# Query and key scales in PSUM for the rotary tables of a six-layer local-attention kernel

## The chip, the cores and the metric

The kernel runs on one core of one Trainium2 chip. The metric is the time of one execution on the device in microseconds. The core has five engines that run their own instruction queues side by side and meet only at semaphores: TensorE (PE, matrix products), VectorE (DVE), ScalarE (ACT), GpSimd (POOL) and SyncE (SP), which here issues the loads and stores. SBUF is the working memory, PSUM the smaller memory in which PE leaves its results.

## The reference

Two blocks work on `x` of shape 8 x 256 x 128 (eight sequences): first a linear attention and a mixture of experts, then a thresholded self-attention and a stack of six local-attention layers with a feed-forward part. The change touches only the stack. What matters of it:

```python
for i in range(6):
    x = attn_layer(shift_tokens(x), Wqkv[i], q_scale[i], k_scale[i], Wo[i]) + x
    x = ffn_layer(shift_tokens(x), ...) + x

def attn_layer(x, Wqkv, qs, ksc, Wo):        # 16 heads of 64
    q, k, v = ...                            # split of x @ Wqkv
    q = l2norm(q) * qs
    k = l2norm(k) * ksc
    q = q * cos * scale + rotate_half(q) * sin * scale
    k = k * cos * inv + rotate_half(k) * sin * inv
    return local_attention(q, k, v) ... @ Wo # windows of 32
```

`qs` and `ksc` are 64 numbers each, other ones in every layer.

## The kernel before

The stack is worked off in 48 units, `u = 8 l + b`, for layer `l` and sequence `b`. Each engine has its own program, in which a unit is a generator, `late(u)`; `interleave` starts a new unit every 32 slots, and tables of slots (`PE_AT`, `ACT_AT`, `DVE_AT`, `POOL_AT`, `SP_AT`) say in which slot each step of a unit stands in its engine's queue. So several units are under way at once, and the order in each queue is fixed when the program is written. A unit has two chunks `c` of 128 rows.

The steps around the change, for one chunk:

- PE projects with the weights in three products per bank (L688 to L690); ACT copies the banks into `raw` (L1024), 128 x 2048 for queries and keys together.
- POOL multiplies `raw` by the cosine table (L1688, two products of 128 x 1024, into `rt`); DVE multiplies the half-swapped `raw` by the sine table (L1497, two products, into `t2`, which the trace calls `t`); POOL adds the two (L1697).
- ACT squares `raw`, DVE sums the squares by head (L1484, L1486), and DVE scales `rt` by the inverse norm (L1503, a copy of 32 columns from SBUF into PSUM, then L1505). PE transposes it (L711), ACT copies it to `qT` (L1052) and `kT` (L1058), and PE makes the scores (L733).
- Further down the unit come softmax (L1517 to L1527), PE's product with the values (L763), the output product (L843), the residual add on DVE (`z_mid`, L1565), ACT's shifted copy `xf` (L882, L883), the means for the layer norm (PE L848, L852), `hn` on DVE (L1576, L1579, L1580), the feed-forward products (L777 to L779, L865) and the second residual add (`z_out`, L1587).

The tables are small: 2 chunks x 2 (query, key) x 64 columns. The constant `rot` holds sine and cosine times the position scale. In each layer they have to be multiplied by that layer's `q_scale` and `k_scale`, which SP loads, spread over the 128 partitions, into the one SBUF buffer `gain` (L1777, in the unit with `b == 2` of the layer before, after both tables of that layer are made). `cos_table(l)` multiplies `const` by `gain` into `rot` in SBUF, since POOL reads it there (four products, L1458). It is called for layer `l + 1` behind `z_out` of the unit with `b == 2`, and so stands in DVE's queue between the second residual add of one unit and `hn` of the next. `sin_table(l)` writes into bank 3 of PSUM (four products, L1468); it is called in the first unit of layer `l`, just ahead of DVE's product with it. For layer 0 both are made at once, in unit 0.

Bank 3 belongs to DVE in the late part: 256 columns of sine table, 64 + 32 columns of norms and reciprocals; the other 160 of its 512 columns are free. PE's L688, the first product of a unit, takes a bank that `hn` of an older unit gives back, and so waits for L1580.

A small helper, `settle`, makes DVE wait for its own instruction before it goes on.

Of the kernel before, what the change touches and what calls it, by code (L numbers as in the profile page):

```python
# [19 lines left out]
TC = S // P  # L20
# [12 lines left out]
DEPTH, HEADS, DH, WIN = 6, 16, 64, 32  # L33
# [70 lines left out]
class Banks:  # L104


    def __init__(self, bufs):
        self.turn, self.at = [(buf, None) for buf in bufs], {}
# [14 lines left out]
class Own:  # L123
# [5 lines left out]
    def settle(self, instruction):  # L129
        self.n += 1  # L130
        instruction.then_inc(self.sem, 1)
        self.engine.wait_ge(self.sem, self.n)
# [92 lines left out]
class Kernel:  # L225


    def __init__(self, nc, ctx, a, out):
        self.nc, self.ctx, self.a, self.out = nc, ctx, a, out
        self.s = {n: ctx.enter_context(nc.semaphore("s_" + n)) for n in SIGNALS}  # L230
        self.used = 0
        self.banks = [ctx.enter_context(nc.psum_tensor(f"bank{k}", [P, 512], F32))[:, :] for k in range(4)]
        self.s_pair = ctx.enter_context(nc.psum_tensor("s_pair", [P, 1024], F32))
        self.o_pair = ctx.enter_context(nc.psum_tensor("o_pair", [P, 1024], F32))
        self.banks += [t[:, n * 512:(n + 1) * 512] for t in (self.s_pair, self.o_pair) for n in range(2)]
        sb = self.sb
        self.xT = sb("xT", [P, NT])
        self.zT = sb("zT", [P, NT])
        self.const = sb("const", [P, KEPT])
        self.ones_d = sb("ones_d", [P, P])  # L240
        self.eps_ln = sb("eps_ln", [P, 1])
        self.eps0 = sb("eps0", [P, 1])
        self.spread_b = sb("spread_b", [P, P], BF16)
        self.mask_b = sb("mask_b", [P, 2, 2 * WIN], BF16)
        self.cols = sb("cols", [P, NROWS])
        self.mod = [sb(f"mod{k}", [P, 6, B]) for k in range(2)]
        self.wqkv = [[sb(f"wqkv{n}_{part}", [P, 512], F32R) for part in ("hi", "lo")]
                     for n in range(WCHUNKS + 1)]
        self.wraw = [sb(f"wraw{k}", [P, 512]) for k in range(2)]
        self.wo = sb("wo", [P, INNER // P, D])  # L250
        self.w1 = [[sb(f"w1_{half}_{part}", [P, DI], F32R) for part in ("hi", "lo")] for half in range(2)]
        self.w2 = sb("w2", [P, len(DIC), D])
        self.rot = [sb(f"rot{k}", [P, TC, 2, DH]) for k in range(2)]
        self.rot_sin = self.banks[3][:, 0:TC * 2 * DH].rearrange("p (c n d) -> p c n d", c=TC, n=2)
        at = TC * 2 * DH
        self.rn_p = [self.banks[3][:, at + n * 2 * HEADS:at + (n + 1) * 2 * HEADS] for n in range(TC)]
        at += TC * 2 * HEADS
        self.rec_p = [self.banks[3][:, at + n * HEADS:at + (n + 1) * HEADS] for n in range(TC)]
        self.gain = sb("gain", [P, 2, DH])
        self.ident = self.const[:, 0:P]  # L260

# [4 lines left out]
    def sb(self, name, shape, dt=F32):  # L266
        self.size(shape, dt)
        return self.ctx.enter_context(self.nc.sbuf_tensor(name, shape, dt))
# [919 lines left out]
def dve_program(k):  # L1188
    dve, s = k.nc.vector, k.s
    own = Own(dve, s["own_dve"])  # L1190
    settle = own.settle
# [252 lines left out]
    def halves_of(table):  # L1444
        return table.rearrange("p (h d) -> p h d", h=2)

    def gain_of(l, n):
        dve.wait_ge(s[f"ld_gain{l % 2}"], 32 * (l // 2 + 1))
        return halves_of(k.gain[:, n, :])

    def cos_table(l):
        src = k.cst("rot").rearrange("p (c k d) -> p c k d", c=TC, k=4)
        if l >= 2:
            dve.wait_ge(s["rot_cos"], 2 * B * (l - 1))
        for n in range(2):
            g = gain_of(l, n)
            for c in range(TC):
                e = dve.tensor_tensor(halves_of(k.rot[l % 2][:, c, n, :]), halves_of(src[:, c, 2 * n, :]), g, ALU.mult)  # L1458
        e.then_inc(s["cos_table"], 1)

    def sin_table(l):
        src = k.cst("rot").rearrange("p (c k d) -> p c k d", c=TC, k=4)
        if l == 0 and k.rot_bank_freed:
            dve.wait_ge(*k.rot_bank_freed)
        for n in range(2):
            g = gain_of(l, n)
            for c in range(TC):
                e = dve.tensor_tensor(halves_of(k.rot_sin[:, c, n, :]), halves_of(src[:, c, 2 * n + 1, :]), g[:, ::-1, :],  # L1468
                                      ALU.mult)
        e.then_inc(s["tables"], 1)  # L1470

    def late(u):
# [69 lines left out]
        if u == 0:  # L1542
            cos_table(0)
# [45 lines left out]
        if b == 2 and l + 1 < DEPTH:  # L1589
            cos_table(l + 1)  # L1590
# [390 lines left out]
```

## Time and profile before

| | us |
|---|---|
| median of the runs | 1996.34 |
| lowest, highest of 3 | 1991.79, 1997.28 |
| profiled execution, its own time | 2005.21 |
| its span in the trace | 2003.9 |

| engine | busy us | share of the span | instructions |
|---|---|---|---|
| PE | 1882.2 | 94% | 34029 |
| DVE | 1601.2 | 80% | 2229 |
| ACT | 1597.2 | 80% | 2751 |
| POOL | 1070.1 | 53% | 523 |

The span runs from the first to the last instruction of the profiled execution. Busy is the time in which an engine has at least one instruction in hand. The late part, with the 48 units, fills the span from about 380 us on. A granted clock of 1.00 means TensorE's full 2.4 GHz, and a mean below 1 over a stretch means that a part of it ran at 1.2 GHz.

### The profile page before, as it was taken

The numbers are of one execution on the slowest core, as the hardware profiler recorded it, in microseconds if no ns is written. First come the engines' busy times: TensorE is split into PE (matmuls) and PEld (weight loads), VectorE is DVE, ScalarE is ACT, GpSimd is POOL, SyncE is SP. The second block draws the span as 40 slices with busy tenths as digits, with TensorE's granted clock in tenths as the row PEclk, the third lists the DMA queues.
The fourth block names the chain that finished last, engine by engine and source line by source line (L and its number), as shares of the span: only waits on it lengthen the run. The fifth ranks groups of instructions, "written<-read, shape, count | busy, mean of one in ns | idle before, by whom it ended". The sixth has DMA issues, their size and how long they took to land.

```text
span 2003.9 us, 77050 instructions
## 1 busy us (share of the span) xinstructions
PE 1882.2 (94%) x34029; PEld 1585.8 (79%) x34029; DVE 1601.2 (80%) x2229; ACT 1597.2 (80%) x2751; POOL 1070.1 (53%) x523
## 2 busy tenths in 40 slices
PE   6999999789998999999999999999999998999987
PEld 4888898667887878787888778887788887888865
DVE  4566665588988898989889798988897988888873
ACT  2678887668886988878898779887888887888864
POOL 4100000375767575676667666767565667666530
PEclk9999999889998999999999999999999999999998
DMA  6000000033343344333443433333333333433331
GB/s 173 12 7 5 5 9 4 2 102 95 96 113 97 99 114 117 93 110 89 118 114 94 116 97 105 110 109 100 110 101 107 103 96 107 112 105 95 100 89 41
DMA packets 120102, 173.89 MB, mean 87 GB/s; under 512 B 25591, under 2 KB 44634, under 8 KB 119770
## 3 DMA queue, kind: packets, MB, share of 16 engines
q1 hardware_dynamic: 119596, 168.92, 30.5%
q8 instruction: 269, 4.41, 0.9%
q14 instruction: 63, 0.52, 0.1%
q10 hardware_dynamic: 174, 0.05, 0.0%
HBM read 117.54 MB, written 51.38 MB: 84 GB/s over the span
## 4 chain that ended last, share of the span: by engine, by line
PE 63%; DVE 12%; POOL 10%; ACT 8%; issue 6%; DMA 0%; ACTq 0%; POOLq 0%; DVEq 0%; SPq 0%
PE o_pair L763 7%; PE bank L711 6%; POOL rt L1697 6%; PE bank L843 5%; PE s_pair L733 5%; PE bank L688 5%; PE bank L690 4%; PE bank L689 4%; PE bank L615 4%; PE bank L745 3%; POOL rt L1688 3%; DVE bank L1484 3%; DVE t L1497 2%; PE bank L865 2%; PE bank L777 1%
## 5 line engine op out<-in xcount | busy, mean ns | idle before, releaser
L1697 POOL TENSOR_TENSOR rt<-rt,t 128x2048 f32<-128x2048 f32 x96 | 439.7, 4580 | 181.1 <-DVE t L1497 177.5
L1688 POOL TENSOR_TENSOR rt<-raw,rot 128x1024 f32<-128x1024 f32 x192 | 455.9, 2374 | 37.1 <-ACT raw L1024 13.3
L688 PE MATMUL bank<-wqkv_hi,xs 128*128 128x512 f32 x576 | 262.4, 456 | 13.8 <-ACT vn L1041 7.5
L1024 ACT ACTIVATE raw<-bank 128x512 f32<-128x512 f32 x384 | 223.9, 595 | 38.5 <-PE bank L690 25.5
L1505 DVE TENSOR_TENSOR rt<-rt,bank 128x2048 f32<-128x2048 f32 x96 | 219.6, 2288 | 28.4 <-POOL rt L1697 26.3
L763 PEld LDWEIGHTS o_pair<-pT,v 64*64 64x64 f32 x12288 | 201.6, 138 | 48.0 <-issue 21.7
L690 PE MATMUL bank<-wqkv_hi,xs 128*128 128x512 f32 x576 | 234.0, 406 | 0.0
L689 PE MATMUL bank<-wqkv_lo,xs 128*128 128x512 f32 x576 | 233.6, 406 | 0.0
L763 PE MATMUL o_pair<-pT,v 64*64 64x32 f32 x12288 | 218.9, 223 | 13.7 <-issue 11.6
L711 PE MATMUL bank<-const,rt 128*128 128x128 f32 x1536 | 222.1, 284 | 7.1 <-DVE rt L1505 5.7
L1484 DVE TENSOR_REDUCE bank<-t 128x32 f32<-128x2048 f32 x96 | 219.5, 2286 | 11.0 <-ACT t L1032 8.0
L1497 DVE TENSOR_TENSOR t<-raw,bank 128x1024 f32<-128x1024 f32 x192 | 225.0, 1213 | 0.6
L1517 DVE TENSOR_REDUCE sm<-s_pair 128x16 f32<-128x1024 f32 x96 | 117.5, 1224 | 130.2 <-PE s_pair L733 130.1
L711 PEld LDWEIGHTS bank<-const,rt 128*128 128x128 f32 x1536 | 176.7, 144 | 30.6 <-issue 8.4
L1032 ACT ACTIVATE t<-raw 128x2048 f32<-128x2048 f32 x96 | 184.0, 1917 | 19.5 <-POOL rt L1697 17.6
L1058 ACT ACTIVATE kT<-bank 128x512 f32<-128x512 f32 x192 | 105.1, 596 | 97.4 <-PE bank L711 95.2
L1710 POOL TENSOR_TENSOR xs<-zT,xs 64x256 fp32r<-64x256 f32 x48 | 35.0, 729 | 275.0 <-ACT xs L883 274.7
L733 PEld LDWEIGHTS s_pair<-kT,qT 64*32 64x32 f32 x12288 | 135.5, 107 | 50.0 <-issue 50.0
L843 PE MATMUL bank<-oT,wo 128*128 128x256 f32 x768 | 173.7, 379 | 0.5 <-DVE hh L1534 0.5
L733 PE MATMUL s_pair<-kT,qT 64*32 64x64 f32 x12288 | 167.0, 227 | 3.5 <-issue 3.5
L843 PEld LDWEIGHTS bank<-oT,wo 128*128 128x128 f32 x768 | 145.4, 190 | 22.0 <-DVE hh L1534 0.7
L1656 POOL TENSOR_TENSOR e_hs<-e_h_b,e_hs 128x256 fp32r<-128x256 f32 x8 | 5.9, 733 | 275.0 <-ACT e_hs L963 275.0
(400 smaller groups left out, 4353.1 us busy)
## 6 DMA issues: line engine op xcount, KB each, us to landing
v<-v_rows SPq DMA_DIRECT2D x288, 256.0 KB, 4.5
v_rows<-vn SPq DMA_DIRECT2D x192, 256.0 KB, 2.6
v<-v_rows SPq DMA_DIRECT2D x96, 192.0 KB, 3.1
wraw<-in_L_ffn_Wqkv_dram SPq DMA_DIRECT2D x36, 256.0 KB, 3.0
wo<-in_L_ffn_Wo_dram SPq DMA_DIRECT2D x24, 128.0 KB
wraw<-in_L_ffn_W_in_dram SPq DMA_DIRECT2D x8, 256.0 KB, 2.6
w_out<-in_L_ffn_W_out_dram SPq DMA_DIRECT2D x8, 256.0 KB, 3.1
wraw<-in_L_ffn_W_dram SPq DMA_DIRECT2D x12, 170.5 KB, 2.3
```

The source lines that it names most:

```text
L688: pe.matmul(bank[:, :], hi, w[0][:, :], start=True, stop=False)
L689: pe.matmul(bank[:, :], hi, w[1][:, :], start=False, stop=False)
L690: return pe.matmul(bank[:, :], lo, w[0][:, :], start=False, stop=True)
L711: e = pe.transpose(bank[:, i * P:(i + 1) * P], k.rt_r[c][:, at:at + P], k.ident)
L733: e = pe.matmul(k.s_pair[WIN * g:WIN * (g + 1), at:at + 2 * WIN], qT[rows, hp, WIN * g:WIN * (g + 1)], k.kT[rows, hp, k0:k0 + 2 * WIN], st ...
L763: e = pe.matmul(k.o_pair[cols, at:at + WIN], k.v2_r[c][rows, g, hp * DH:(hp + 1) * DH], k.pT_r[c][rows, hp, WIN * g:WIN * (g + 1)], start= ...
L843: e = pe.matmul(bank[:, 0:S], k.wo[:, n, :], k.oT_r[u % 2][:, n, :], start=(n == 0), stop=(n == INNER // P - 1))
L1024: act.activation(k.raw_r[c][:, n * 512:(n + 1) * 512], k.one.at["qk", j][:, :], ACT.Copy)\
L1484: dve.tensor_reduce(k.rn_p[c], heads(k.t2[:, :]), AX.X, ALU.add).then_inc(s["sq_sum"], 1)
L1497: e = dve.tensor_tensor(pairs(k.t2[:, part]), pairs(k.raw_r[c][:, part])[:, :, ::-1, :], sinv, ALU.mult)
L1688: e = pool.tensor_tensor(heads(k.rt_r[c][:, part]), heads(k.raw_r[c][:, part]), cosv, ALU.mult)
L1697: pool.tensor_tensor(k.rt_r[c][:, :], k.rt_r[c][:, :], k.t2[:, :], ALU.add).then_inc(s["rot_add"], 1)
```

## The change

For layers 1 to 5, `cos_table(l)` first copies the scales, 128 x 128 numbers, from `gain` into 128 free columns of bank 3 in PSUM (`gain_p`), and DVE waits for the copy. Both tables of the layer then read the scales there. Layer 0 reads `gain` in SBUF as before. The wait for the load of `gain` stands ahead of the copy, once, and no longer ahead of the products.

```diff
         self.rec_p = [self.banks[3][:, at + n * HEADS:at + (n + 1) * HEADS] for n in range(TC)]
+        at += TC * HEADS
+        self.gain_p = self.banks[3][:, at:at + 2 * DH].rearrange("p (n d) -> p n d", n=2)
         self.gain = sb("gain", [P, 2, DH])
...
     def gain_of(l, n):
-        dve.wait_ge(s[f"ld_gain{l % 2}"], 32 * (l // 2 + 1))
+        if l:
+            return halves_of(k.gain_p[:, n, :])
+        dve.wait_ge(s["ld_gain0"], 32)
         return halves_of(k.gain[:, n, :])

     def cos_table(l):
         src = k.cst("rot").rearrange("p (c k d) -> p c k d", c=TC, k=4)
         if l >= 2:
             dve.wait_ge(s["rot_cos"], 2 * B * (l - 1))
+        if l:
+            dve.wait_ge(s[f"ld_gain{l % 2}"], 32 * (l // 2 + 1))
+            settle(dve.tensor_copy(k.gain_p[:, :, :], k.gain[:, :, :]))
         for n in range(2):
```

The listing of DVE's queue shows one place of each kind. The cosine table of layer 1, before: L1587 is `z_out` of unit 2, L1576 and L1579 make `hn`.

```order
784 L1587 SCALAR_TENSOR_TENSOR zT<-bank,cols,zT 128x256 [waits s_pe_w2]
785 L1458 TENSOR_TENSOR rot<-const,gain 128x64 [waits s_ld_gain1]
786 L1458 TENSOR_TENSOR rot<-const,gain 128x64
787 L1458 TENSOR_TENSOR rot<-const,gain 128x64 [waits s_ld_gain1]
788 L1458 TENSOR_TENSOR rot<-const,gain 128x64
789 L1576 SCALAR_TENSOR_TENSOR bank<-lnf,cols,bank 128x256 [waits s_ln_sd]
```

The same place in the changed kernel, whose line numbers are higher by up to seven.

```order
784 L1594 SCALAR_TENSOR_TENSOR zT<-bank,cols,zT 128x256 [waits s_pe_w2]
785 L1461 COPY bank<-gain 128x128 [waits s_ld_gain1]
786 L1465 TENSOR_TENSOR rot<-const,bank 128x64 [waits s_own_dve]
787 L1465 TENSOR_TENSOR rot<-const,bank 128x64 x3
788 L1583 SCALAR_TENSOR_TENSOR bank<-lnf,cols,bank 128x256 [waits s_ln_sd]
```

One instruction is new, the copy, and the first product waits for it; the neighbours are the same. The sine table of layer 1, before, between the scaling of `rt` (L1505) and the products with the sine table (L1497), with `z_mid` (L1565) behind them:

```order
834 L1505 TENSOR_TENSOR rt<-rt,bank 128x2048 [waits s_rot_add,s_own_dve]
835 L1468 TENSOR_TENSOR bank<-const,gain 128x64 [waits s_ld_gain1]
836 L1468 TENSOR_TENSOR bank<-const,gain 128x64
837 L1468 TENSOR_TENSOR bank<-const,gain 128x64 [waits s_ld_gain1]
838 L1468 TENSOR_TENSOR bank<-const,gain 128x64
839 L1497 TENSOR_TENSOR t<-raw,bank 128x1024 [waits s_tables,s_raw]
840 L1497 TENSOR_TENSOR t<-raw,bank 128x1024
841 L1565 TENSOR_TENSOR zT<-zT,bank 128x256 [waits s_pe_wo]
```

And in the changed kernel:

```order
833 L1512 TENSOR_TENSOR rt<-rt,bank 128x2048 [waits s_rot_add,s_own_dve]
834 L1475 TENSOR_TENSOR bank<-const,bank 128x64 x4
835 L1504 TENSOR_TENSOR t<-raw,bank 128x1024 [waits s_tables,s_raw]
836 L1504 TENSOR_TENSOR t<-raw,bank 128x1024
837 L1572 TENSOR_TENSOR zT<-zT,bank 128x256 [waits s_pe_wo]
```

The four products now have one input in SBUF and one in PSUM, and wait for nothing; nothing else moved.

## Rows read from the trace of the kernel before

**Rows 1.** Busy us of each engine in a stretch; x, instructions; then PEclk, DMA, GB/s.
```profile
540.00:571.00 31.00, 30.91 (x646) 25.70 (x646) 27.91 (x32) 27.56 (x46) 20.11 (x9) 1.00 0.30 83
```
**Rows 2.** Instructions that read `gain`: ns min/median/max, first and last start.
```profile
L1458 DVE TENSOR_TENSOR rot<-const,gain x24: 209/213/1782, 381.1 to 1628.4; 128x64 f32<-128x64 f32 x24
L1468 DVE TENSOR_TENSOR bank<-const,gain x24: 219/224/2392, 381.6 to 1683.8; 128x64 f32<-128x64 f32 x24
```
**Rows 3.** Groups of instructions of DVE by shape: xcount, busy us, mean ns, idle before.
```profile
L1587 DVE SCALAR_TENSOR_TENSOR zT<-bank,cols,zT 128x256 f32<-128x256 f32 x48 | 22.8, 475 | 7.1 <-PE bank L865 7.1
L1468 DVE TENSOR_TENSOR bank<-const,gain 128x64 f32<-128x64 f32 x24 | 22.2, 989 | 0.0
...
L1458 DVE TENSOR_TENSOR rot<-const,gain 128x64 f32<-128x64 f32 x24 | 11.5, 536 | 0.0
...
L1594 DVE SCALAR_TENSOR_TENSOR zT<-zT,mod,xT 128x256 f32<-128x256 f32 x8 | 3.5, 481 | 0.1
```
**Rows 4.** Chain of work at layer 1's sine table: start us, us, what.
```profile
633.78 4.12 DVE bank L1468 x4
...
638.00 2.35 DVE t L1497 x2
640.35 0.34 DVE zT L1565
...
641.14 0.42 ACT xf L883
```
**Rows 5.** Timeline of POOL there: start, us, instruction, [idle before, releaser].
```profile
632.88 4.79 POOL L1688 TENSOR_TENSOR rt<-raw,rot 128x1024 f32<-128x1024 f32 x2
640.49 4.53 POOL L1697 TENSOR_TENSOR rt<-rt,t 128x2048 f32<-128x2048 f32 x1 [2.83 <-DVE t L1497]
```
**Rows 6.** Timeline of PE there.
```profile
641.70 1.19 PE L848 MATMUL bank<-xf,ones_d 128*128 128x256 f32 x2 [3.58 <-ACT xf L883]
642.82 1.18 PE L733 MATMUL s_pair<-kT,qT 64*32 64x64 f32 x64
```
**Rows 7.** Timeline of ACT there.
```profile
641.58 1.09 ACT L1052 ACTIVATE qT<-bank 128x512 f32<-128x512 f32 x2
```
**Rows 8.** Timeline of DVE: cosine tables of layer 0 and of layer 1.
```profile
381.11 0.62 DVE L1458 TENSOR_TENSOR rot<-const,gain 128x64 f32<-128x64 f32 x4
...
579.04 2.19 DVE L1458 TENSOR_TENSOR rot<-const,gain 128x64 f32<-128x64 f32 x4
```
**Rows 9.** Timeline of POOL at layer 1's cosine table.
```profile
575.90 4.84 POOL L1688 TENSOR_TENSOR rt<-raw,rot 128x1024 f32<-128x1024 f32 x2
```
**Rows 10.** Timeline of PE there.
```profile
582.72 0.50 PE L688 MATMUL bank<-wqkv_hi,xs 128*128 128x512 f32 x1 [1.79 <-DVE hn L1580]
```
**Rows 11.** Single lines of DVE: ns min/median/max of one instruction.
```profile
L1503 DVE COPY bank<-rn x96: 179/182/187, 394.6 to 1933.1; 128x32 f32<-128x32 f32 x96
...
L1497 DVE TENSOR_TENSOR t<-raw,bank x192: 1208/1212/1222, 382.4 to 1921.5; 128x1024 f32<-128x1024 f32 x192
...
L1397 DVE TENSOR_SCALAR e_small<-e_small x8: 168/168/716, 109.6 to 393.1; 128x2 f32<-128x2 f32 x8
```
**Rows 12.** Stretches of 14 us behind the sine tables: layers 1, 2, all five.
```profile
634.00:648.00 14.00, 10.42 (x167) 8.30 (x167) 13.41 (x15) 6.09 (x13) 9.96 (x5) 0.76 0.31 77
897.00:911.00 14.00, 10.42 (x172) 8.57 (x171) 13.76 (x16) 6.82 (x14) 10.52 (x5) 0.88 0.33 82
...
sum 70.00, PE 51.48 PEld 41.98 DVE 68.41 ACT 32.76 POOL 52.18; mean PE 10.30 PEld 8.40 DVE 13.68 ACT 6.55 POOL 10.44
```
**Rows 13.** Stretches of 14 us at the cosine tables: layers 2, 3, 5, all five.
```profile
843.00:857.00 14.00, 12.37 (x245) 10.21 (x238) 11.79 (x15) 11.51 (x19) 5.93 (x2) 1.00 0.44 128
1102.00:1116.00 14.00, 11.22 (x162) 9.13 (x154) 8.55 (x13) 8.43 (x16) 6.05 (x2) 0.76 0.43 127
...
1626.00:1640.00 14.00, 12.07 (x208) 10.08 (x201) 10.34 (x16) 10.12 (x17) 6.69 (x2) 0.88 0.51 143
sum 70.00, PE 59.95 PEld 49.47 DVE 54.25 ACT 52.65 POOL 31.81; mean PE 11.99 PEld 9.89 DVE 10.85 ACT 10.53 POOL 6.36
```

## Prediction, made before the changed kernel had run

> **What bounds the kernel now.** I read the windows first. In an ordinary stretch of the late part, TensorE (PE) is busy for 30.91 of 31.00 us at a granted clock of 1.00, its upper level of 2.4 GHz; VectorE (DVE) is busy for 27.91 us and GpSimd (POOL) for 20.11 [rows 1]. PE is the bound there, so a time is won only where PE now stands still or runs at the lower level. The diff touches two places of layers 1 to 5 and none of the matmuls, so the next thing read was what those two places cost PE.
>
> Next, the instructions that read `gain`. A cosine-table product (L1458) has a median of 213 ns but a longest of 1782, a sine-table product (L1468) 224 ns and 2392 [rows 2]. By the groups with their means, the 24 cosine products take 24 x 536 = 12.9 us where 24 x 213 = 5.1 would do, and the 24 sine products 24 x 989 = 23.7 us where 24 x 224 = 5.4 would do [rows 2, 3]. So 7.8 us and 18.3 us are stall. Layer 0's four cosine products, at 381 us, take 0.62 us together [rows 8]; the surplus belongs to the five later layers: 1.55 us a cosine table and 3.7 us a sine table.
>
> What holds them? At the sine table of layer 1, four products run from 633.70 to 637.90 [rows 4], while POOL's two L1688 products run from 632.88 to 637.67 [rows 5]; at the cosine table, the four take 2.19 us from 579.04, and POOL's two L1688, 4.84 us from 575.90, end at 580.74 [rows 8, 9]. In both places DVE gets free when POOL's instruction ends. The products have two tensor inputs in SBUF (`const` and `gain`). L1497, with one input in SBUF and one in PSUM, takes 1208 to 1222 ns in 192 cases [rows 11], though POOL is busy for two thirds of the time [rows 1]: never held. In the listing, the first and third product of each table before carry the wait on `ld_gain`; a late load is not the cause, for the third cosine product carries that wait too and is short (the four together are one long and three of 213 ns).
>
> The rule of the Trainium skill for this stands on SBUF — State Buffer, section Who interferes with whom: a VectorE instruction with two SBUF inputs and a GpSimd one that reads SBUF exclude each other for a whole instruction, and one SBUF input outside the two-port modes doesn't contend. By that rule the whole surplus goes; the rows above say the same without it.
>
> **The change, part by part.** (1) *The four sine products, layers 1 to 5.* They read `gain_p` in PSUM and `const` in SBUF, the operand kinds of L1497, so I take 4 x 0.135 + 0.1 = about 0.6 us in place of 4.2. Who waits now: the chain goes L1468 (4.12), L1497 (2.35), L1565 (the residual add), ScalarE's (ACT) L883 at 641.14 [rows 4], PE's L848 at 641.70 after 3.58 us without work, so PE was free at 638.12 [rows 6]. Over the five layers the windows behind the sine tables hold 51.48 us of PE in 70.00, a gap of 18.52 us, or 3.6 and more each [rows 12]; that is the size of the stall. With DVE 3.6 us earlier, L848 could start at 638.1, just when PE is free. What is late next is the L733 behind it: it starts at 642.82, and the ACT copies of `qT` that it reads run from 641.58 to 642.67, right behind L883 [rows 4, 6, 7]. Moved by 3.6 they end at 639.1, while PE would be at it by 638.7 (L848 without the low clock, some 0.6 us). So about 0.5 us of gap stays per layer: 18.5 - 2.5 = **16.0 us won**.
>
> (2) *The clock behind those gaps.* In the five windows the granted clock is 0.76 once and 0.88 four times, against 1.00 in the ordinary stretch [rows 1, 12]; the last three of the five read 0.88 like the second; the engine had stood still just before. Missing are 14 x 0.24 = 3.4 us and 14 x 0.12 = 1.7 us four times, 10.1 us; 0.7 of the first lies in the gap itself. **9.4 us won**, if no low stretch comes in its place; half of it as the lower bound.
>
> (3) *The four cosine products.* 1.55 us of stall leave DVE at each. Behind them stand L1576, L1579 and L1580 (`hn`) and then L1497. PE's L688 starts at 582.72 after 1.79 us without work, released by L1580 [rows 10]. The five windows behind the cosine tables hold 59.95 us of PE in 70.00, so 10 us of gap, each of 1.6 to 2.8 [rows 13]. Every gap is longer than the stall.
>
> (4) *The copy.* One 128x128 `tensor_copy` from SBUF to PSUM per layer, with a wait of DVE on itself behind it. Its nearest row is L1503, the same kind of copy with 32 columns: 182 ns [rows 11]. The slope from table product to L1497 is (1212 - 224) / (1024 - 64) = 1.03 ns a column, so 182 + 96 x 1.03 = 0.28 us, and with the wait 0.32. It lies before the cosine products on the very path of (3): 5 x (1.55 - 0.32) = **6.1 us won** there. Bounds: 0.18 us if it were as short as L1503, and 0.28 + 1.55 if POOL holds it. Against that stands that L1503 spans only 179 to 187 ns in 96 cases, with POOL busy two thirds of the time. An SBUF-to-SBUF `tensor_scalar` of two columns (L1397) goes from 168 to 716 ns [rows 11], so single-input instructions can be held as well, but no case shows it with PSUM as output.
>
> (5) *The clock behind the cosine gaps.* Two of these five windows show it, 0.76 in layer 3's and 0.88 in layer 5's [rows 13]. With 1.23 us off, the second gap falls from 1.93 to 0.7 us, and I count its 1.7 us as **won**; the first falls only from 2.78 to 1.55, and I leave its 3.4 us.
>
> (6) *Reading from PSUM.* No row has the new operands at 64 columns. The nearest pair: L1587, with one input in PSUM, takes 475 ns, and L1594 with both tensors in SBUF 481, same size [rows 3]. I price it at nothing. VectorE: DVE Perf Modes of the Trainium skill, section The TRN2 errata, speaks against this: its table gives a PSUM source 120 fixed cycles and an SBUF source 58, so 62 cycles or 0.065 us a product. By that the eight products of a layer would cost 0.5 us more, 2.6 us in all; the pair of rows doesn't show it.
>
> (7) *Waits and queues.* The wait on `ld_gain` moves from the products to the copy at the same place, so nobody is queued behind it who was not. The sine table loses its waits. SyncE's reload of `gain` still waits for both tables of the layer before. Nothing is moved on PE, ACT, POOL or SyncE.
>
> Sum: 16.0 + 9.4 + 6.1 + 1.7 = 33.2 us off the profiled execution's 2005.2, so 1972. The runs' median is 1996.34, 0.44% less than the profiled one; the same 33.2 off gives 1963.1. The own range of this case: least 15.0 + 4.7 + 5.0 = 24.7 (clock half won), most 18.5 + 9.4 + 6.8 + 5.0 = 39.7, so 1957 to 1972.
>
> **The rivals.** *A, the gaps close but the clock doesn't follow.* The low stretches could open elsewhere. For it: layer 2's cosine window has a gap of 1.6 us and a clock of 1.00, layer 5's one of 1.9 and 0.88 [rows 13], so gaps that stay may well get a low stretch that they don't have now. Against: the ordinary stretch keeps 1.00. Won: 16.0 + 6.1 = 22, so 1974.
>
> *B, part of it is given back at the next meeting.* POOL at the sine table wins only the 2.83 us that it waited, not 3.6 [rows 5], since its own two products end at 637.67; if PE's later waits hang on POOL (L1697, then the split of the next weights, L1623 and L1624), each sine table gives 2.8, and the cosine gain is lost in POOL's chain: 14 us won, 1982. Against: DVE's next use of that sum is L1505, behind the whole softmax, about 0.4 us after POOL would be done.
>
> *C, the copy is held.* If the copy of 128 columns reads through the shared way as L1397 seems to, it takes 1.8 us in place of the first cosine product; (3) and (5) turn into -5 x 0.32: 16.0 + 9.4 - 1.6 = 23.8, so 1972.5. VectorE: DVE Perf Modes, section Why PSUM operands drop a tier, says that the two-port mode of such a copy is barred when PSUM is involved, which is against this rival.
>
> *D, slower: the hold doesn't depend on where the scales lie.* If POOL holds any short DVE instruction that reads `const`, the change does not do what it says: stalls stay, and each copy adds 0.32 us at least and a second hold of up to 2.4 at most, 5 x 0.32 = 1.6 to 5 x 2.4 = 12 us. Time: 1998 to 2008. It decides from the point where one SBUF input is enough to be held. L1497's narrow spread is the evidence against it.
>
> **How the numbers follow.** The forecast has 0.56, A 0.19, B 0.10, C 0.07, D 0.04; 0.04 is left for what I don't see. Predicted is 1963. The range reaches from the forecast's lower end, with 2 us for the measurement's spread, over A and C, to B with the same 2: 1955 to 1984. A measurement of this kernel tells 0.3% (6 us) from no change. The forecast, A, B and C all lie beyond it on the fast side: 0.92 faster. D and the rest are split: 0.04 the same, 0.04 slower.
>
> **What would show it.** Right: no table product above 0.23 us in layers 1 to 5; the copy at 0.27 to 0.30 us; PE's gap before L848 at the layer's start under 0.6 us and the clock of those windows at 1.00; the gap before L688 behind the cosine table down by 1.2 us. For C, a copy of 1.5 us or more. For A, short gaps and as much low clock as before. For B, POOL waits at L1697 that shrink while PE's gaps before L852 or L745 grow. For D, the products still end with POOL's L1688. The prediction is wrong above all if (1) holds and the total moves less than 20 us: then what PE won was owed to a wait further on that I took for slack.

## The result, and the profile after

The changed kernel was measured four times, each time beside the kernel before: first on its own, then once in each of the three sets in which the experiments ran (one of these, e7_w1_later, was meant as another kernel; its part below tells why it is the same). Each set has its own runs of the kernel before, and a difference below is taken within one set.

| measured | changed, median us | before, median us | difference | ratio, 95% interval |
|---|---|---|---|---|
| first | 1967.63 | 1994.46 | -26.8 | 0.9866 [0.9842, 0.9890] |
| e4_changed | 1962.12 | 1997.00 | -34.9 | 0.9843 [0.9813, 0.9872] |
| e7_w1_later | 1956.86 | 1994.70 | -37.8 | 0.9819 [0.9796, 0.9842] |
| e9_changed_again | 1958.95 | 1995.68 | -36.7 | 0.9831 [0.9805, 0.9857] |

The kernel is faster by 27 to 38 us; 33.2 was predicted, and 1963 us as the time. The forecast lies inside the four measurements. The two profiled executions, 2005.2 and 1964.4 us, lie 40.8 apart: the one of before is slower than each of its timed runs (1984.1 to 2005.03 us in all sets), and its mean granted clock, 0.970, is at the low end of theirs (0.968 to 0.980).

The instructions that the diff touches, in the profile after (one row for each line; ns min/median/max, first and last start us), to be read against [rows 2]:

```profile
L1461 DVE COPY bank<-gain x5: 282/282/283, 578.9 to 1590.5; 128x128 f32<-128x128 f32 x5
L1465 DVE TENSOR_TENSOR rot<-const,bank x20: 214/215/221, 579.2 to 1591.2; 128x64 f32<-128x64 f32 x20
L1475 DVE TENSOR_TENSOR bank<-const,bank x20: 222/222/223, 629.6 to 1641.8; 128x64 f32<-128x64 f32 x20
```

No product of layers 1 to 5 is held any more, out of 40: the longest was 2392 ns and is 223. The copy takes 0.28 us each time. Beside POOL's instructions it looks like this; first DVE, then POOL, in order of time, at layer 1's cosine table:

```profile
578.86 0.28 DVE L1461 COPY bank<-gain 128x128 f32<-128x128 f32 x1
579.18 0.61 DVE L1465 TENSOR_TENSOR rot<-const,bank 128x64 f32<-128x64 f32 x4
579.71 0.48 DVE L1583 SCALAR_TENSOR_TENSOR bank<-lnf,cols,bank 128x256 f32<-128x256 f32 x1
```
```profile
575.73 4.85 POOL L1695 TENSOR_TENSOR rt<-raw,rot 128x1024 f32<-128x1024 f32 x2
```

POOL works until 580.58, and both the copy and the four products end before that; in [rows 8] the products ended when POOL did. At the sine table, DVE, POOL and PE:

```profile
629.58 0.62 DVE L1475 TENSOR_TENSOR bank<-const,bank 128x64 f32<-128x64 f32 x4
630.30 2.35 DVE L1504 TENSOR_TENSOR t<-raw,bank 128x1024 f32<-128x1024 f32 x2
632.57 0.41 DVE L1572 TENSOR_TENSOR zT<-zT,bank 128x256 f32<-128x256 f32 x1
```
```profile
629.05 4.82 POOL L1695 TENSOR_TENSOR rt<-raw,rot 128x1024 f32<-128x1024 f32 x2
633.95 4.59 POOL L1704 TENSOR_TENSOR rt<-rt,t 128x2048 f32<-128x2048 f32 x1
```
```profile
633.14 0.86 PE L735 MATMUL s_pair<-kT,qT 64*32 64x64 f32 x64
634.01 0.67 PE L850 MATMUL bank<-xf,ones_d 128*128 128x256 f32 x2
634.61 0.86 PE L735 MATMUL s_pair<-kT,qT 64*32 64x64 f32 x64
```

PE goes from one row to the next without a pause, where 3.58 us stood in [rows 6], and POOL's addition starts right behind its own products. The stretches of 14 us behind the five sine tables, to be read against [rows 12] (busy us of PE, its weight loads, DVE, ACT, POOL; then the clock):

```profile
630.00:644.00 14.00, 13.99 (x346) 11.09 (x347) 13.61 (x17) 11.49 (x20) 13.61 (x7) 1.00 0.36 89
...
sum 70.00, PE 69.95 PEld 55.18 DVE 68.02 ACT 57.40 POOL 68.03; mean PE 13.99 PEld 11.04 DVE 13.60 ACT 11.48 POOL 13.61
```

PE's gap there was 18.5 us and is nothing; the clock is 1.00 in all five. The stretches at the cosine tables, against [rows 13]; layers 1, 3 and 5:

```profile
579.00:593.00 14.00, 13.32 (x262) 11.02 (x257) 11.72 (x17) 12.45 (x21) 6.16 (x2) 1.00 0.42 127
...
1083.00:1097.00 14.00, 11.26 (x142) 9.22 (x134) 8.41 (x14) 9.38 (x16) 5.75 (x2) 0.88 0.41 122
...
1591.00:1605.00 14.00, 12.89 (x242) 11.01 (x240) 11.31 (x15) 12.34 (x21) 5.82 (x2) 1.00 0.44 122
sum 70.00, PE 64.37 PEld 53.55 DVE 54.92 ACT 59.32 POOL 29.48; mean PE 12.87 PEld 10.71 DVE 10.98 ACT 11.86 POOL 5.90
```

PE has 64.37 us instead of 59.95, so 4.4 us of gap went; almost none of it in layer 3, whose 11.22 are now 11.26.

### The profile page after: what moved, and what is told of

It is laid out like the page before. It is cut to its first block, busy times and chain, and to the rows that moved or that the text cites. A ratio compares the mean times of both kernels' runs of the same rounds, so it can differ in the third digit from the quotient of the medians.

```text
span 1963.1 us, 77055 instructions
## 1 busy us (share of the span) xinstructions
PE 1860.7 (95%) x34029; PEld 1563.9 (80%) x34029; DVE 1577.5 (80%) x2234; ACT 1595.7 (81%) x2751; POOL 1071.2 (55%) x523
## 4 chain that ended last, share of the span: by engine, by line
PE 65%; POOL 11%; DVE 10%; ACT 8%; issue 6%; DMA 0%; ACTq 0%; POOLq 0%; SPq 0%; DVEq 0%
PE o_pair L765 7%; PE bank L713 6%; POOL rt L1704 6%; PE bank L845 6%; PE s_pair L735 5%; PE bank L690 5%; PE bank L692 4%; PE bank L691 4%; PE bank L617 4%; POOL rt L1695 3%; PE bank L747 3%; DVE bank L1491 3%; PE bank L867 2%; DVE t L1504 2%; PE bank L779 2%
## 5 line engine op out<-in xcount | busy, mean ns | idle before, releaser
L1704 POOL TENSOR_TENSOR rt<-rt,t 128x2048 f32<-128x2048 f32 x96 | 440.1, 4584 | 154.3 <-DVE t L1504 149.9
L690 PE MATMUL bank<-wqkv_hi,xs 128*128 128x512 f32 x576 | 256.3, 445 | 14.2 <-ACT vn L1043 8.7
L765 PEld LDWEIGHTS o_pair<-pT,v 64*64 64x64 f32 x12288 | 195.3, 135 | 45.5 <-issue 20.3
L692 PE MATMUL bank<-wqkv_hi,xs 128*128 128x512 f32 x576 | 230.0, 399 | 0.0
L691 PE MATMUL bank<-wqkv_lo,xs 128*128 128x512 f32 x576 | 229.1, 398 | 0.0
L713 PE MATMUL bank<-const,rt 128*128 128x128 f32 x1536 | 217.1, 279 | 7.2 <-DVE rt L1512 5.7
L765 PE MATMUL o_pair<-pT,v 64*64 64x32 f32 x12288 | 212.4, 221 | 11.8 <-issue 10.0
L713 PEld LDWEIGHTS bank<-const,rt 128*128 128x128 f32 x1536 | 172.5, 141 | 30.2 <-issue 7.7
L1717 POOL TENSOR_TENSOR xs<-zT,xs 64x256 fp32r<-64x256 f32 x48 | 35.1, 732 | 261.9 <-ACT xs L885 261.6
L735 PEld LDWEIGHTS s_pair<-kT,qT 64*32 64x32 f32 x12288 | 134.4, 106 | 49.9 <-issue 49.7
L735 PE MATMUL s_pair<-kT,qT 64*32 64x64 f32 x12288 | 165.8, 225 | 4.0 <-issue 4.0
```

The source lines that it names most:

```text
L690: pe.matmul(bank[:, :], hi, w[0][:, :], start=True, stop=False)
L691: pe.matmul(bank[:, :], hi, w[1][:, :], start=False, stop=False)
L692: return pe.matmul(bank[:, :], lo, w[0][:, :], start=False, stop=True)
L713: e = pe.transpose(bank[:, i * P:(i + 1) * P], k.rt_r[c][:, at:at + P], k.ident)
L735: e = pe.matmul(k.s_pair[WIN * g:WIN * (g + 1), at:at + 2 * WIN], qT[rows, hp, WIN * g:WIN * (g + 1)], k.kT[rows, hp, k0:k0 + 2 * WIN], st ...
L765: e = pe.matmul(k.o_pair[cols, at:at + WIN], k.v2_r[c][rows, g, hp * DH:(hp + 1) * DH], k.pT_r[c][rows, hp, WIN * g:WIN * (g + 1)], start= ...
```

## The experiments

**Each part alone.** The first set had the changed kernel once more, each half alone, and the same copy to another place.

> The changed kernel once more, in five rounds, so that the parts can be set against it. The four runs of it so far have a median of 1967.6 us against 1994.5 before, 26.8 less; the two profiled executions differ by 40.8. Theory: the 26.8 is the gaps of TensorE, which the traces put at 23.6 us less over the layers, and only some 3 us of clock; then this gives 0.985 to 0.989 again, and an execution with more half-clock stretches is longer by half their length. Rival: the profiled pair is the typical one, clock and gaps together, then 0.980.

Measured: 1962.12 us, ratio 0.9843. That is just outside the 0.985 to 0.989 that I expected: the first measurement, 0.9866, was at the weak end. The rival's 0.980 isn't reached either.

e1_sine_only leaves the copy in place and lets `cos_table` read SBUF:

```diff
     def cos_table(l):
...
-            g = gain_of(l, n)
+            g = halves_of(k.gain[:, n, :]) if l else gain_of(l, n)
```

> Only the sine tables read the scales in PSUM; the copy stays and the cosine tables read SBUF as before. Theory: the sine part won the larger share. Its gaps were 18.5 us in five layers and are gone, and the cosine stall of 1.55 us per layer stays with the copy (0.32) ahead of it: 26.8 less some 6 to 8, so about 19 us under before, ratio 0.990. TensorE's gap before L850 at a layer's start under 0.5 us, the one before L690 behind the cosine table 1.5 to 2.8 us. Rival, the gain needs both since the time is given back at the next meeting: under 13 us, ratio above 0.9935.

Measured: 1968.17 us, ratio 0.9862 [0.9829, 0.9894], 28.8 us under before and 6.1 over the changed kernel of this set. That is more than the 19 expected: I had scaled the sine part down to the first, weak result. PE's waits (engine, line, what it waited for: us in all, times, longest):

```profile
PE bank L854 <- ACT pT L1074: 8.2, 5, 1.8
PE bank L690 <- DVE hn L1587: 6.0, 5, 1.8
PE bank L850 <- ACT xf L885: 3.5, 3, 1.5
```

The wait for `xf` is down from 21.5 us in before to 3.5, and the wait for `hn` behind the cosine table stays.

e2_cosine_only has the same edit in `sin_table` and not in `cos_table`.

> Only the cosine tables read the scales in PSUM; the sine tables read SBUF as before. Theory: 1.23 us per layer, 6 us in all, ratio 0.997, and the gap of 3.6 to 3.9 us before L850 stays with its clock. Rival, the cosine gain is lost in GpSimd's chain: ratio 1.000. Second rival, it brings clock along too: 0.994.

Measured: 1990.68 us, ratio 0.9972 [0.9952, 0.9991], 6.3 us under before, as the theory had it; both rivals' values, 1.000 and 0.994, lie outside the interval.

```profile
PE bank L850 <- ACT xf L885: 22.6, 8, 3.9
...
PE bank L690 <- DVE hn L1587: 1.8, 4, 0.5
```

The two waits have changed roles. 28.8 and 6.3 make 35.1, and the whole change gave 34.9 in the same set. Each part alone also carries the copy, 1.6 us by the prediction, so 36.7 would be the sum without counting it twice; with intervals of 4 to 7 us to either side of each figure the parts add up, and neither needs the other.

**The same copy to SBUF.** e3_sbuf_twin changes only where `gain_p` lies:

```diff
-        self.gain_p = self.banks[3][:, at:at + 2 * DH].rearrange("p (n d) -> p n d", n=2)
+        self.gain_p = sb("gain_twin", [P, 2, DH])
```

> The same copy and the same waits, but the copy goes to a second buffer in SBUF, from which both tables read. If the place of the scales is the cause, all stalls are back: products up to 1.8 us (cosine) and 2.4 us (sine), time as before or up to 0.3 x 5 = 1.6 us more, ratio 1.000 to 1.001. Rival, the copy and the waits that left the products did it: ratio 0.987 as changed. It also shows whether a 128-column copy from SBUF to SBUF is held: the theory of the dedicated way for one input says 0.2 to 0.3 us, the one that a copy within SBUF uses both ways says up to 1.8 us, in which case it takes the stall of the first cosine product on itself.

Measured: 1997.01 us, ratio 1.0008 [0.9989, 1.0027]: nothing is left of the gain. The copy and the waits that moved are worth nothing by themselves; the place of the scales is the cause. First DVE, then POOL, at layer 1's cosine table of this kernel:

```profile
578.30 1.79 DVE L1461 COPY gain_twin<-gain 128x128 f32<-128x128 f32 x1
580.13 0.63 DVE L1465 TENSOR_TENSOR rot<-const,gain_twin 128x64 f32<-128x64 f32 x4
```
```profile
575.17 4.84 POOL L1695 TENSOR_TENSOR rt<-raw,rot 128x1024 f32<-128x1024 f32 x2
```

The copy, one input, SBUF to SBUF, is held until POOL's product ends at 580.01; into PSUM the same copy took 0.28 us. It takes the stall on itself, and the products behind it run free. The sine products of this kernel, in the groups of instructions (count, busy us, mean ns), are held as in [rows 3]: 22.5 us in the 20 of layers 1 to 5, where [rows 3] has 22.2 us in 24 with layer 0's four short ones:

```profile
L1475 DVE TENSOR_TENSOR bank<-const,gain_twin 128x64 f32<-128x64 f32 x20 | 22.5, 1188 | 0.0
L1461 DVE COPY gain_twin<-gain 128x128 f32<-128x128 f32 x5 | 8.9, 1779 | 0.0
```

So the prediction's rival C was a real mechanism, for a copy whose output lies in SBUF. It agrees with the Trainium skill: SBUF — State Buffer, section Who interferes with whom, lists `copy` among the instructions that can enter a two-port mode and then exclude GpSimd, and VectorE: DVE Perf Modes, section Why PSUM operands drop a tier, bars that mode with a PSUM operand.

**A delay put back.** Three kernels put one, two or three reductions ahead of each sine table of layers 1 to 5; the results are not used, and POOL holds none of them (1217 to 1223 ns in all 30). Of the triple one:

```diff
         if b == 0:
+            if l:
+                for m in range(3):
+                    dve.tensor_reduce(k.banks[3][:, 480 + 4 * m:484 + 4 * m],
+                                      k.cst("rot")[:, 0:256].unsqueeze(1).to_broadcast([P, 4, 256]),
+                                      AX.X, ALU.add)
             sin_table(l)
```

> The changed kernel with one reduction of 4x256 columns (about 1.2 us, a single SBUF input, result unused, into free PSUM columns) ahead of each sine table of layers 1 to 5. Theory: VectorE stands on the only path there, so the delay of 1.2 us shows as a gap before TensorE's L850 and costs 5 x 1.2 = 6 us, little more, since gaps of this size mostly don't bring the lower clock: 1973 to 1975. Rival, there is slack at this place once the stall is gone: under 2 us.

> The changed kernel with two reductions, 2.4 us, ahead of each sine table. One of 1.2 us cost 7.8 us more than the changed kernel of the same call and three, 3.6 us, cost 29.0. Theory: 5 x 2.4 = 12 us of gap and then the clock: if the lower level comes in with the gap's length, this lies between, 15 to 22 us above changed; if every delay cost in proportion, it would be 16 by the single one and 19 by the triple. What tells is the half-clock time of the layers in the trace: near changed's up to 1.2 us, as high as before's at 3.6.

> The same with three such reductions, 3.6 us, as long as the stall that the change removed. Theory: all of the sine part comes back, gaps of 3.6 us and the clock behind them: 18 to 20 us more than changed if the clock counts for little, 25 to 28 if it counts for the 9.4 us of the prediction. The distance to three times the result of the single delay is the price of the clock. Rival, the stall's harm was GpSimd's and not VectorE's lateness: under 10 us.

| kernel | delay per layer us | over the changed kernel of the same set | PE's waits for `xf` us | lower-clock loss us |
|---|---|---|---|---|
| changed | 0 | 0 | 3.0 to 3.5 | 1.7 to 8.5 |
| e5_delay_1 | 1.2 | 1964.65 - 1956.86 = 7.8 | 9.0 | 11.9 |
| e10_delay_2 | 2.4 | 1973.49 - 1958.95 = 14.5 | 14.2 | 8.5 |
| e6_delay_3 | 3.6 | 1985.88 - 1956.86 = 29.0 | 20.0 | 25.6 |

The last column is half of the time at the lower clock between the residual adds (L1565, in the changed kernel L1572) of the first unit of layer 0 and the first unit of layer 5, added up from the trace's record of the granted clock, one execution each; for the changed kernel it is the span of its four profiles. The row of PE's waits in e6_delay_3 and what DVE did at layer 1:

```profile
PE bank L850 <- ACT xf L885: 20.0, 8, 3.4
```
```profile
628.44 3.48 DVE L1554 TENSOR_REDUCE bank<-const 128x4 f32<-128x1024 f32 x3
631.83 0.61 DVE L1475 TENSOR_TENSOR bank<-const,bank 128x64 f32<-128x64 f32 x4
```

From the single delay on, nearly all that DVE loses here PE loses too: the waits grow by about 5.5, 11 and 16.5 us for 6, 12 and 18 us of delay. The triple delay costs 29.0 us, and the sine stall that it stands for was worth 28.8. That settles that VectorE's lateness did the harm, and not something else about the held products. Three expectations missed in size: e5_delay_1 was to take 1973 to 1975 us, worked out from the weak first measurement, and took 1964.65; the double delay's 14.5 us lie just under the 15 to 22 expected, and the triple one's 29.0 just over 25 to 28. The time grows by 2 and 4 us more than the waits with the short delays, and by 12.5 with the long one, whose lower-clock time is as high as in the kernels that have the stall (30.7 us in the profile of before, 27.3 in e2_cosine_only, 22.2 in e3_sbuf_twin).

That column is one execution for each kernel, but the record has the mean granted clock of every timed run too. One minus that clock, times the span, is what the lower level can have cost at most, since a part of it falls where PE stands still anyway. The next table has its mean over the timed runs of each kernel, uncertain by some 2 us, and beside it the clock of the profiled execution in the 14 us behind each of the five sine tables:

| kernel | stall or delay us | clock behind the sine tables of layers 1 to 5 | lower-clock loss, mean of the timed runs, us |
|---|---|---|---|
| before | 3.7 | 0.76, 0.88, 0.88, 0.88, 0.88 | 53.2, 52.0, 50.7 in the three sets |
| e2_cosine_only | 3.7 | 0.76, 0.76, 0.88, 0.76, 0.76 | 52.5 |
| e3_sbuf_twin | 3.7 | 0.88, 0.88, 0.88, 0.77, 0.80 | 52.2 |
| e6_delay_3 | 3.6 | 0.76, 0.76, 0.88, 0.76, 0.88 | 51.0 |
| e10_delay_2 | 2.4 | 0.88, 0.88, 1.00, 1.00, 0.88 | 39.1 |
| e5_delay_1 | 1.2 | 1.00 in all five | 34.6 |
| e1_sine_only | none | 1.00 in all five | 38.3 |
| changed | none | 1.00 in all 20 of four profiles | 36.0, 34.8, 34.0 |

So a stall of 3.6 us costs more than three of 1.2 because the lower clock comes on top, and that is not chance: the ten timed runs of e6_delay_3 lose 47.5 us or more each, those of the changed kernel in the same set 41.1 or less. The lower clock follows every one of the 20 long stalls, no matter whether they come from the held products or from the reductions, three of the five of 2.4 us, and none of the 30 places where the stall is gone or 1.2 us.

**A gap that stays.** In five places, one near the end of each of the layers 0 to 4, PE waits 8.2 us in all before L854, the layer norm's second product, since POOL splits a weight chunk (L1630, L1631) ahead of an addition (L1704). e7_w1_later set the split's slot behind the addition's:

```diff
-POOL_AT = dict(xs=4, zero=8, w0=15, cos0=40, w1=41, add0=43, ...
+POOL_AT = dict(xs=4, zero=8, w0=15, cos0=40, w1=44, add0=43, ...
```

> The changed kernel with GpSimd's split of the next layer's second weight chunk behind the addition of chunk 0 (L1704) and no longer ahead of it. It aims at the gap of 1.5 to 1.8 us before L854 that stays in layers 1 to 5. Theory: the addition comes 1.9 us earlier, the gap closes, 5 x 1.6 = 8 us less than changed. Rival: the split then delays the cosine products of chunk 1 by the same 1.9 us, and the gap moves to another place: no change or up to 5 us more.

This moved nothing: within a unit the steps run in the order of the code, and GpSimd's 801 recorded instructions stand in the same order as those of the changed kernel. It is one more measurement of it, 0.9819, and its difference to the others, 0.9831 to 0.9866, shows how far two measurements of one kernel may lie apart. e8_w1_behind swaps the steps in the code:

```diff
-        yield from t.to("w1")
-        split(1)
         yield from t.to("add0")
         rotate_add(0)
+        yield from t.to("w1")
+        split(1)
```

> The changed kernel with GpSimd's split of the next layer's weight chunk really behind the addition of chunk 0: the two steps are swapped in the program, since the edit of the slot number alone (the run before) left the order of the queue as it was. Theory: the addition comes 1.9 us earlier, ScalarE's L1034 and with it TensorE's L854 too, and the gap of 1.4 to 1.8 us there closes: 5 x 1.6 = 8 us less than changed, a little more if a half-clock stretch goes with it. Rival: the gap moves to another place, no change.

> The changed kernel once more, as the measure for the two others of this call. Expected 0.982 to 0.987 of before.

Measured: e9_changed_again 1958.95 us, e8_w1_behind 1965.72, ratio 0.9870 [0.9844, 0.9897], 6.8 us slower than it. The rival held, that the gap moves to another place; whether the kernel is truly slower is not clear, as the two intervals overlap. PE's waits in the layers of e8_w1_behind, and then of e9_changed_again:

```profile
PE bank L779 <- ACT qT L1054: 11.6, 5, 3.0
PE o_pair L765 <- issue: 7.7, 9, 2.2
```
```profile
PE bank L854 <- ACT pT L1074: 8.4, 5, 1.8
PE o_pair L765 <- issue: 8.4, 8, 2.8
```

The wait before L854 is gone, and one of 11.6 us before L779 stands in its place, 3.2 us more than went. None of the kernels tried is faster than the changed one.

## Why the prediction was right, point by point

**The bound and the stall.** Right. PE was the bound, the stalls were those of instructions that read two operands in SBUF while POOL worked, and all of them are gone. e3_sbuf_twin shows that nothing else in the diff counts, and rival D (the hold doesn't depend on the place) is out. Rival B (part is given back at the next meeting) didn't come either: PE's waits before L854 are 8.2 us as before, and those before L747, the prediction's L745, 7.5 for 7.7. Rival C is out for this kernel, as the copy was never held.

**(1) The sine gaps.** 16.0 us were forecast, 18.5 went. The step that failed is "what is late next": I let the L733 behind L848 wait for the copies of `qT` that stand just ahead of it in time. In the profile after, it starts at 634.61, while that copy (L1054, 633.89 to 634.98) still runs, so it reads another `qT`. The program says the same: a chunk's scores wait for their copies once, ahead of the first half; this L735 is the second half of chunk 0, and the copy belongs to chunk 1. That one comes after another in time isn't yet that it waits for it. The 2.5 us that I kept back weren't due. (The start 633.70 that the prediction gives for the sine products is that of the timeline; the chain in [rows 4] has 633.78. Nothing hangs on it.)

**(2) The clock behind them.** Right: 0.76 and 0.88 became 1.00, and the delays show that the stall itself brings the lower clock there. But the lower clock comes at other places too. In before, three of the five stretches around the wait ahead of L852 ran at 0.77, and I hadn't counted them; in the profile after, all five have 1.00, with the same gap. Before and after, the first two:

```profile
606.00:621.00 15.00, 13.26 (x228) 10.62 (x227) 11.82 (x14) 10.20 (x17) 14.42 (x8) 0.77 0.45 124
869.00:884.00 15.00, 13.24 (x228) 10.40 (x228) 12.27 (x14) 10.29 (x18) 14.43 (x8) 0.77 0.41 113
```
```profile
604.00:619.00 15.00, 13.24 (x242) 10.19 (x240) 12.27 (x14) 12.48 (x22) 14.47 (x8) 1.00 0.55 144
857.00:872.00 15.00, 13.24 (x242) 10.12 (x240) 12.28 (x14) 12.49 (x22) 14.48 (x8) 1.00 0.56 146
```

That is 3 x 15 x 0.23 = 10.4 us in this pair, and probably the main reason why it shows 40.8 us and the medians 27 to 38. This place differs from execution to execution without a sine stall as well: in the profile of e1_sine_only it holds some 12 of the 18.8 us that the lower clock costs over the layers. Rival A (the clock opens elsewhere) didn't come: that cost is 1.7 to 8.5 us in four profiles of the changed kernel, 22.2 and 30.7 in the two with all stalls, and over all timed runs the loss fell by 17 us in each of the three sets.

**(3) and (5) The cosine part.** 6.1 us of gap were forecast, 4.4 went in the profiled pair, 6.3 us of time in e2_cosine_only. In layers 1, 2 and 4 the gap before L690 fell from 1.79, 1.50 and 1.62 us to 0.54, 0.28 and 0.53, as forecast. In layer 3 PE's gap didn't move, though DVE took 1.2 us less from `z_out` to the end of `hn`, which comes at 1084.84. PE before and after:

```profile
1105.50 0.44 PE L763 MATMUL o_pair<-pT,v 64*64 64x32 f32 x8 [2.78 <-issue]
```
```profile
1086.09 0.32 PE L765 MATMUL o_pair<-pT,v 64*64 64x32 f32 x8 [2.75 <-issue]
```

The step that failed is "every gap is longer than the stall": it took all five gaps from the windows of [rows 13] as gaps before L688. This one lies inside the products with the values, eight before their end, where the program has no wait; before the change `hn` ended 0.1 us ahead of its end, so the two looked tied. Layer 5's gap lies in that group too, and fell from 1.93 to 1.10. A pause of 2.2 to 2.8 us stands there in layer 3 of every kernel of the first set and in all four profiles of the changed one. The trace names no releaser for it; I leave it open. With the shorter gap in layer 5 its 0.88 did turn to 1.00, as (5) had it.

**(4) The copy.** 0.28 us as worked out from the slope, and 0.32 with the wait (578.86 to 579.18).

**(6) Reading from PSUM.** The products take 215 and 222 ns, against 213 and 224. The 62 extra cycles that follow from the Trainium skill's figures for a PSUM source (VectorE: DVE Perf Modes, section The TRN2 errata) don't show in products that have one input in each memory.

**The sum.** 33.2 us was close, with parts that erred in both directions: 2.5 us too little for the sine gaps, 1.7 too much for the cosine gaps, so that the 22.1 of gaps came out as 22.9 by some luck. For the clock 11.1 were forecast. Of the 35 to 38 us in the three sets 12 to 15 are left when 22.9 are taken off, and the lower-clock loss of the timed runs, which is an upper bound, fell by 17: the clock was sized somewhat too small. Of the 26.8 of the first measurement only 4 would be left.

## What to carry to other kernels

Look among short VectorE instructions for a maximum far above the median: here such rows (213 and 1782 ns, 224 and 2392) led to a collision with GpSimd that the sums by engine hide. Where the engine stands on the path of the bound engine at that place, a small operand moved to PSUM can be worth many times the instructions' own duration: here 40 products of 0.22 us, 8.8 us in all, were worth 27 to 38 us. What moves an operand must not itself be of the kind that is held: a copy within SBUF only changes who waits. And a stall's price is not its length, as the delays show: three times the delay cost 3.7 times as much. But a gap whose releaser the trace doesn't name should not be counted as won.

## What was not expected of the hardware

A copy of 128 columns within SBUF was held for 1.5 us, 1768 to 1794 ns in all five cases, and the same copy into PSUM never, 281 to 286 ns in all 50 cases of the ten kernels that have it. The same gap of TensorE, 1.74 to 1.77 us before the layer norm's second product, was followed by the lower clock in the profile of before (0.77 over 15 us) and not in that of after (1.00), and in e9_changed_again, the same kernel as after, the first of these stretches reads 0.89:

```profile
603.00:618.00 15.00, 13.25 (x235) 10.33 (x233) 11.41 (x14) 11.47 (x19) 14.43 (x8) 0.89 0.46 127
```

Behind the sine tables the clock followed the stall far more regularly: lower after all 20 of 3.6 us and more, and after none of 1.2. In between, with 2.4 us, it fell in three layers of five. So between the short and the long a gap's length doesn't tell by itself whether the clock falls, and one program differs from execution to execution. What decides it there was not settled.
